# A seven-layer kernel on eight cores: residual rows enter the accumulation banks by identity products, the exponent applies the layer norm's scale and shift, and the gated layer's weights are split four pieces ahead

## The chip, the cores and the metric

The kernel runs on all 8 cores of one Trainium2 chip, two dies of four cores. Each core computes its own 128 of the 1024 rows (tokens), and no core reads what another one computes. TensorE (PE) does the matrix products into 8 PSUM banks, VectorE (DVE), ScalarE (ACT) and GpSimd (POOL) do the elementwise work, SyncE (SP) issues most transfers. The metric is the device time of the slowest core, in microseconds (us).

## The reference, cut to what matters

Four pairs of a cross attention and a feed-forward layer, each with a residual and a layer norm in front. The change touches the seam between the last three:

```python
x = x + _L2_xattn_ref(_layernorm(x), ctx, ctx, mask, Wq, Wk, Wv, Wo)   # rotary attention
x = x + _L2_ffn_ref(_layernorm(x), W_gate, W_up, W_down)               # gated layer, below
x = x + _L3_xattn_ref(_layernorm(x), ctx, ctx)                         # linear attention, below
x = x + _L3_ffn_ref(_layernorm(x), gate_w, gate_z, ...)                # quantised layer

# gated:   (silu(xn @ W_gate.T) * (xn @ W_up.T)) @ W_down.T            width 1376
# linear:  q = softmax(xn, over 8 of each head)   k = softmax(ctx, over tokens)
#          out = q @ (k.T @ v)                    64 heads of width 8
# layernorm(x) = (x - mean) / sqrt(var + 1e-5)
```

## The kernel before, in words

Each core keeps its rows `x_own` (128 x 512, fp32) in SBUF. The program of each engine is written out by hand: every layer is a `Phase` whose functions `scalar`, `vector`, `gpsimd` and `tensor` issue that engine's instructions in order, and a `schedule`, a list of (step, number), sets the order of the steps on all engines alike (`run`, L90). An engine works through its instructions strictly in the order they are written, so one that waits holds up everything behind it.

**Split weights.** The last query weights of the rotary attention and all weights of the gated layer are multiplied as a high and a low part. A piece of 128 x 1024 is loaded by SP (L210) into one of 10 buffers, ACT copies it to a rounded high part (`high`, L218, the instruction at L226), and DVE and POOL subtract to get the low part (`low`, L228, the instruction at L234): DVE the first 5/8 of the columns, POOL the rest. Each part has 4 buffers (`SPLIT`). PE then does three products per 512 columns (L54, L55, L59 in the gate and up steps, L261 to L263 in the down steps) and waits for both low parts first. The gated layer has 18 such pieces: two each for gate 0, up 0, gate 1, up 1, gate 2, up 2, down 0, down 1 and down 2; here they are counted from the first, so that gate 1 begins with the fifth. Its steps are

```python
schedule = [("gate", 0), ("up", 0), ("gate", 1), ("up", 1), ("turn", 0), ("gate", 2), ("up", 2), ("turn", 1), ("down", 0), ("down", 1), ("turn", 2), ("down", 2)]
```

`with_splits` (L248) puts the splitting of a piece `AHEAD` places on around each step: before the change `AHEAD` is 3, and of the two splits that go with a step the first stands ahead of it and the second behind (`before=1`). The first `AHEAD` pieces are split in the step `ahead` at the end of the rotary attention (L896), ahead of its last output products, and of DVE's addition of the attention's output to `x_own` (L1236).

**End of the rotary attention.** DVE: low parts, addition (L1236), statistics (L113 to L115), centring (L136). PE turns the centred rows (L318), ACT copies them (L325), DVE takes their low part (L330) and then computes the row scales `rstd` by Newton steps on 128 x 1 columns (L99 to L109). They are needed first by ACT's Silu of gate 0 (L1528).

**Gated layer.** Gate and up give `hidden` (L1547); `turn` transposes it on PE (L1589), ACT keeps the high part (L1533), DVE the low part (L1551); `down` accumulates into bank 7, `y_ps`. At the end DVE adds the bank to `x_own` (L1557) and normalises it whole (`normalise`: statistics, `rstd`, L123).

**Linear attention.** ACT takes the exponent of the normed rows (L1675). PE multiplies it with the masked key-value product (L1701, 128 x 144 per 128 columns: 128 values, 16 denominators). DVE divides (L1685, L1687) in two halves, PE transposes the result into bank 2 (L1708), DVE adds the bank to `x_own` (L1691), normalises (L123), PE turns the rows (L318), and the quantised layer's bf16 products begin (L1920). ACT's table of functions changes once for Silu, once for this exponent and once back.

Semaphore names that occur below: `x_normed` counts finished norms, `weights_high` the high parts, `f2_...` belongs to the gated layer, `n3_...` to the linear attention; `group_k_ready` and `group_kT_copied` are semaphores of the attention layers that the change uses again.

## Time and profile before

| | us |
|---|---|
| median of 3 runs | 380.28 (378.12, 380.28, 397.15) |
| the profiled execution | 377.09 |
| its spans, cores 0 to 7 | 371.1, 374.1, 367.3, 372.2, 370.6, 375.3, 370.0, 371.2 |
| the profiled core (5): busy PE, DVE, ACT, POOL | 316.6, 229.8, 136.0, 98.2 |

The span runs from a core's first to its last instruction; 377.09 - 375.3 = 1.8 us of the execution's time lie outside it. The page and the rows below are of core 5, the slowest, unless another is named. Stages of core 5 that matter here: the rotary attention ends at about 285 us, the gated layer's products run from 288.7 to 319.1, the linear attention from 319.1 to 332, and the quantised layer from there to 375.3.

### The profile page before, as it was taken

How to read it: one execution, taken by the hardware profiler on the slowest of the kernel's cores; microseconds unless marked ns; L12 is line 12 of the kernel's file. 1: busy time of each engine (PE TensorE's matmuls, PEld its weight loads, DVE VectorE, ACT ScalarE, POOL GpSimd, SP SyncE). 2: the span in 40 equal slices, each digit the busy share in tenths (PEclk: the TensorE clock that was granted, in tenths of full speed). 3: DMA queues.
4: the chain of work that ended last, by engine and by line, in shares of the span. 5: the costliest groups of instructions: out<-in, count | busy, mean ns of one | idle time of the engine just before them, and what ended most of it. 6: DMA issues, size and time to landing. Idle time of an engine off the chain costs nothing.

```text
span 375.3 us, 4846 instructions; the slowest of 8 cores (367.3 to 375.3 us)
## 1 busy us (share of the span) xinstructions
PE 316.6 (84%) x1555; PEld 212.4 (57%) x1555; DVE 229.8 (61%) x654; ACT 136.0 (36%) x356; POOL 98.2 (26%) x118
## 2 busy tenths in 40 slices
PE   0599789896899999998798789999988788459994
PEld 0498747555666656654453546656645575248770
DVE  5746475054875576754445478776648776656773
ACT  3345302133434423433101343434242684017651
POOL 1340400300221111100001422222214579005552
PEclk9999769998999999999989999999999999659997
DMA  7899994859868799998527699999999431910000
GB/s 195 214 300 340 324 327 164 145 146 233 239 157 252 154 235 224 292 267 344 181 79 236 219 219 222 260 298 308 336 278 356 134 127 12 193 22 2 2 0 29
DMA packets 26068, 75.65 MB, mean 202 GB/s; under 512 B 3326, under 2 KB 4122, under 8 KB 26036
## 3 DMA queue, kind: packets, MB, share of 16 engines
q1 hardware_dynamic: 19440, 59.54, 50.1%
q0 software_dynamic: 6080, 15.29, 22.0%
q10 hardware_dynamic: 516, 0.44, 0.4%
q8 instruction: 14, 0.23, 0.2%
q14 instruction: 18, 0.15, 0.1%
HBM read 78.61 MB, written 0.32 MB: 210 GB/s over the span
## 4 chain that ended last, share of the span: by engine, by line
PE 57%; DVE 21%; ACT 7%; issue 6%; DMA 5%; POOL 3%; DVEq 0%; ACTq 0%; POOLq 0%
PE bank L1359 11%; PE bank L1251 8%; DMA sb_weights<-in_a_w 4%; PE bank L1281 4%; PE bank L1320 4%; PE bank L725 3%; PE bank L1350 3%; PE bank L1289 2%; ACT sb_probsT L1869 2%; PE bank L965 2%; PE bank L261 2%; DVE sb_f_gate L1894 2%; PE bank L713 2%; DVE sb_weights_low L234 1%; PE bank L263 1%
## 5 line engine op out<-in xcount | busy, mean ns | idle before, releaser
L1359 PE MATMUL bank<-sb_weights,sb_heads 128*128 128x512 f32 x128 | 60.0, 596 | 2.7 <-DVE sb_heads L1219 0.9
L1251 PE MATMUL bank<-sb_weights,sb_x_normed_turned 128*128 128x512 f32 x88 | 40.7, 594 | 0.7 <-ACT sb_x_normed_turned L325 0.7
L998 POOL TENSOR_TENSOR sb_probs<-sb_probs,sb_a_rtotal 128x256 f32<-128x256 f32 (+1 forms) x16 | 10.8, 672 | 116.7 <-DVE sb_a_rtotal L1208 116.7
L234 DVE TENSOR_TENSOR sb_weights_low<-sb_weights,sb_weights_high 128x640 fp32r<-128x640 f32 (+3 forms) x28 | 32.2, 1180 | 4.5 <-ACT sb_weights_high L226 4.0
L1359 PEld LDWEIGHTS bank<-sb_weights,sb_heads 128*128 128x128 f32 x128 | 22.6, 191 | 21.4 <-issue 18.3
L234 POOL TENSOR_TENSOR sb_weights_low<-sb_weights,sb_weights_high 128x384 fp32r<-128x384 f32 (+2 forms) x18 | 23.8, 1348 | 14.2 <-ACT sb_weights_high L226 14.1
L226 ACT ACTIVATE sb_weights_high<-sb_weights 128x1024 fp32r<-128x1024 f32 (+2 forms) x28 | 26.4, 994 | 0.7 <-PE bank L263 0.7
L1920 PEld LDWEIGHTS bank<-sb_f_x_part,sb_wide_weights 128*128 128x128 bf16 x336 | 22.1, 106 | 7.4 <-issue 3.5
L1068 ACT ACTIVATE sb_qT<-bank 128x512 f32<-128x512 f32 x16 | 9.6, 597 | 41.9 <-PE bank L1289 41.9
L1920 PE MATMUL bank<-sb_f_x_part,sb_wide_weights 128*128 128x128 bf16 x336 | 23.2, 233 | 0.7 <-ACT sb_f_x_part L1858 0.7
L1251 PEld LDWEIGHTS bank<-sb_weights,sb_x_normed_turned 128*128 128x128 f32 x88 | 15.6, 190 | 13.9 <-issue 12.9
L1097 ACT ACTIVATE sb_probs<-bank,sb_a_nbias 128x128 f32<-128x128 f32 x32 | 11.3, 366 | 24.0 <-DVE sb_a_nbias L1205 24.0
L1016 POOL TENSOR_TENSOR sb_q_rows<-sb_a_q_cos,sb_a_q_sin 128x512 f32<-128x512 f32 x8 | 10.1, 1259 | 33.6 <-DVE sb_a_q_sin L1161 33.6
L1952 PE MATMUL bank<-sb_wide_weights,sb_f_hidden 128*128 128x512 f32 x28 | 16.2, 662 | 2.3 <-DVE sb_f_hidden L1903 2.3
L1281 PE MATMUL bank<-sb_wide_weights,sb_a_x_turned_swapped 128*128 128x256 f32 x64 | 16.0, 394 | 0.8 <-ACT sb_a_x_turned_swapped L1032 0.8
L965 PE MATMUL bank<-sb_wide_weights,sb_ctx_turned_own 128*128 128x256 f32 x64 | 15.2, 385 | 1.5 <-issue 1.5
L703 PE MATMUL bank<-sb_l_x_high,sb_l_ctx_parts 128*128 128x512 f32 x12 | 7.2, 601 | 10.7 <-POOL sb_l_x_low L487 10.7
L1281 PEld LDWEIGHTS bank<-sb_wide_weights,sb_a_x_turned_swapped 128*128 128x128 f32 x64 | 12.7, 201 | 5.9 <-issue 2.9
L1894 DVE SCALAR_TENSOR_TENSOR sb_f_gate<-bank,sb_f_scales,sb_f_gate 128x128 f32<-128x128 f32 x42 | 14.7, 350 | 1.5
L1204 DVE TENSOR_REDUCE sb_a_max<-bank 128x4 f32<-128x512 f32 x8 | 5.5, 691 | 15.2 <-PE bank L1320 15.0
L597 DVE TENSOR_REDUCE sb_l_nbias<-bank 128x1 f32<-128x512 f32 x12 | 8.1, 688 | 10.2 <-PE bank L704 10.2
L965 PEld LDWEIGHTS bank<-sb_wide_weights,sb_ctx_turned_own 128*128 128x128 f32 x64 | 11.8, 190 | 3.4 <-issue 1.9
(299 smaller groups left out, 670.6 us busy)
## 6 DMA issues: line engine op xcount, KB each, us to landing
sb_weights<-in_a_w SPq DMA_DIRECT2D x72, 512.0 KB, 12.5
sb_wide_weights<-in_a_w SPq DMA_DIRECT2D x8, 512.0 KB, 12.6
sb_wide_weights<-in_f_down POOLq DMA_DIRECT2D x7, 512.0 KB, 15.1
sb_wide_weights<-f_minus_down_zeros POOLq DMA_DIRECT2D x7, 512.0 KB, 11.2
sb_wide_weights<-in_f_gate_up POOLq DMA_DIRECT2D x7, 512.0 KB, 13.7
sb_wide_weights<-f_minus_gate_up_zeros POOLq DMA_DIRECT2D x7, 512.0 KB, 10.2
sb_weights<-in_f_down SPq DMA_DIRECT2D x5, 512.0 KB, 5.0
sb_weights<-in_f_gate SPq DMA_DIRECT2D x4, 512.0 KB, 11.8
```

Source lines behind the costliest of these rows:

```text
L226: act.activation(self.hi[k % SPLIT][piece.rows, piece.cols], self.raw[n % RAW][piece.rows, piece.cols], ACT.Copy).then_inc(self.s_high, 1)
L234: eng.tensor_tensor(self.lo[k % SPLIT][r, c], self.raw[n % RAW][r, c], self.hi[k % SPLIT][r, c].bitcast(F32), ALU.subtract).then_inc(self. ...
L725: last = pe.matmul(o_ps[:, r * P + b * C:r * P + (b + 1) * C], pT[s % 2][:, k, :], ctxT[min(t, 1)][:, k, b * C:(b + 1) * C], start=(k == 0 ...
L965: last = pe.matmul(pair_ps[pair][:, at:at + KV], m.ctxT_own[:, k, :], wkv[:, g * PIECE + k * KV:g * PIECE + (k + 1) * KV], start=(k == 0), ...
L1097: last = act.activation(prob[:, j, :], s_ps[:, j * KEYS:(j + 1) * KEYS], ACT.Exp, bias=nb[:, j:j + 1], accum_out=tot[:, j:j + 1])
L1251: last = pe.matmul(q_ps[g][:, :], m.xT[:, k, :], w[:, i * D:(i + 1) * D], start=(k == 0), stop=(k == KT - 1))
L1281: last = pe.matmul(kv_ps[:, 0:KV], rows, w[:, k * KV:(k + 1) * KV], start=(k == 0), stop=(k == KT - 1))
L1320: last = pe.matmul(s_ps[:, at * KEYS:(at + 1) * KEYS], qT[:, b, 2 * hp:2 * hp + 2, :].rearrange("p h r -> p (h r)"), kT[:, 0, b * C:(b + 1 ...
L1359: last = pe.matmul(y_ps[:, :], o[:, h, :, :].rearrange("p b r -> p (b r)"), w[:, i * D:(i + 1) * D], start=(g == 0 and h == 0), stop=(g == ...
L1894: ins = ve.scalar_tensor_tensor(a, ps, scale, a, ALU.mult, ALU.add)
L1920: last = pe.matmul(ps[:, g * P:(g + 1) * P], gu[:, t, c:c + P], xp[i][:, g, :], start=start and g == 0 and i == parts[0], stop=stop and g ...
L1952: last = pe.matmul(y_ps[:, :], hid[:, w, :], wd[:, t, :], start=(t == 0), stop=(t == QT - 1))
```

## The change

It does four things.

1. `AHEAD` is 4, and both splits of a step stand behind it (`before` left at 0).
2. The gated layer's DVE addition (L1557) is gone: PE adds `x_own` to bank 7 by a product of `x_own`'s rows with the identity, first in `down` 0, ahead of its waits. DVE takes the statistics from the bank. ACT copies the bank back to `x_own` after DVE has read it.
3. DVE no longer writes the normed rows (L123) there. It computes one column `shift` = -mean x rstd, and ACT's exponent reads `x_own` with `scale=rstd` and `bias=shift`.
4. In the linear attention the rows enter bank 2 by an identity product too, the four transposes (L1708) become ordinary products with the identity that accumulate on it, DVE takes the statistics from the bank (no addition at L1691) and ACT copies the bank to `x_own`.

```diff
-AHEAD = SPLIT - 1
+AHEAD = SPLIT
...
-def row_statistics(m, ve, order, x):
+def row_statistics(m, ve, order, x, read=None):
     order.link(ve.bn_stats(m.stats[:, :], x))
+    if read:
+        ve.sem_inc(*read)
     order.link(ve.bn_aggr(m.mean_var[:, :], m.stats[:, :]))
...
-        ph.schedule = m.stream.with_splits(schedule, pieces, before=1)
+        ph.schedule = m.stream.with_splits(schedule, pieces)
...
         ve.wait_ge(s_y, len(chunks))
-        order.link(ve.tensor_tensor(m.x_own[:, :], m.x_own[:, :], y_ps[:, :], ALU.add))
-        normalise(m, ve, order, m.xn[:, :], m.x_own[:, :]).then_inc(m.s_xn, 1)
+        beside.vector_last(ve, order)
...
         def down(c):
+            if c == 0:
+                pe.matmul(y_ps[:, :], m.ident[:, :], m.x_own[:, :], start=True, stop=False)
             pe.wait_ge(s_hTl, c + 1)
...
+    def rows_scaled(ve, order):
+        row_statistics(m, ve, order, before.y_ps[:, :], (s_stat, 1))
+        row_scales(m, ve, order)
+        ve.scalar_tensor_tensor(shift[:, :], m.mean_var[:, 0:1], -1.0, m.rstd[:, :], ALU.mult, ALU.mult).then_inc(m.s_xn, 1)
...
     def scalar(act):
 
+        act.wait_ge(s_stat, base + 1)
+        act.activation(m.x_own[:, :], before.y_ps[:, :], ACT.Copy).then_inc(s_own, 1)
+        act.wait_ge(s_own, base + 1)
         act.wait_ge(m.s_xn, normed(6))
-        act.activation(eq[:, :], m.xn[:, :], ACT.Exp).then_inc(s_eq, 1)
+        act.activation(eq[:, :], m.x_own[:, :], ACT.Exp, scale=m.rstd[:, 0:1], bias=shift[:, 0:1]).then_inc(s_eq, 1)
+        act.wait_ge(s_stat, base + 2)
+        act.activation(m.x_own[:, :], y_ps[:, :], ACT.Copy).then_inc(s_own, 1)
...
         ve.wait_ge(s_y, 1)
-        order.link(ve.tensor_tensor(m.x_own[:, :], m.x_own[:, :], y_ps[:, :], ALU.add))
-        normalise(m, ve, order, m.xn[:, :], m.x_own[:, :]).then_inc(m.s_xn, 1)
+        row_statistics(m, ve, order, y_ps[:, :], (s_stat, 1))
+        row_scales(m, ve, order)
+        ve.wait_ge(s_own, base + 2)
+        scaled_rows(m, ve, m.xn[:, :], m.x_own[:, :]).then_inc(m.s_xn, 1)
...
+        pe.wait_ge(s_own, base + 1)
+        pe.wait_ge(s_kvm, 2)
+        pe.matmul(y_ps[:, :], m.ident[:, :], m.x_own[:, :], start=True, stop=False)
         pe.wait_ge(s_eq, 1)
-        pe.wait_ge(s_kvm, 2)
...
-            last = pe.transpose(y_ps[:, k * P:(k + 1) * P], y[:, k, :, :].rearrange("p h e -> p (h e)"), m.ident[:, :])
+            last = pe.matmul(y_ps[:, k * P:(k + 1) * P], y[:, k, :, :].rearrange("p h e -> p (h e)"), m.ident[:, :], start=False, stop=(k == KT - 1))
```

The order of the built programs differs at three places that matter. Line numbers of the changed program are 2 or more higher.

VectorE at the end of the rotary attention, before. `weights_6` to `weights_8` are the gated layer's first three pieces, `weights_9` the fourth; bank 7 holds the attention's output:

```order
L234 TENSOR_TENSOR sb_weights_low_2<-sb_weights_6,sb_weights_high_2 128x640 [waits weights_high]
L234 TENSOR_TENSOR sb_weights_low_3<-sb_weights_7,sb_weights_high_3 128x640 [waits weights_high]
L234 TENSOR_TENSOR sb_weights_low_0<-sb_weights_8,sb_weights_high_0 128x640 [waits weights_high]
L1236 TENSOR_TENSOR sb_x_own<-sb_x_own,bank7 128x512 [waits group_projected]
L113 BN_STATS sb_ln_stats<-sb_x_own 128x6 [waits vector_order]
L114 BN_AGGR sb_ln_mean_var<-sb_ln_stats 128x2 [waits vector_order]
L115 TENSOR_SCALAR sb_ln_var<-sb_ln_mean_var 128x1 [waits vector_order]
```

and now:

```order
L236 TENSOR_TENSOR sb_weights_low_2<-sb_weights_6,sb_weights_high_2 128x640 [waits weights_high]
L236 TENSOR_TENSOR sb_weights_low_3<-sb_weights_7,sb_weights_high_3 128x640 [waits weights_high]
L236 TENSOR_TENSOR sb_weights_low_0<-sb_weights_8,sb_weights_high_0 128x640 [waits weights_high]
L236 TENSOR_TENSOR sb_weights_low_1<-sb_weights_9,sb_weights_high_1 128x640 [waits weights_high]
L1238 TENSOR_TENSOR sb_x_own<-sb_x_own,bank7 128x512 [waits group_projected]
L113 BN_STATS sb_ln_stats<-sb_x_own 128x6 [waits vector_order]
L116 BN_AGGR sb_ln_mean_var<-sb_ln_stats 128x2 [waits vector_order]
L117 TENSOR_SCALAR sb_ln_var<-sb_ln_mean_var 128x1 [waits vector_order]
```

The fourth piece's low part has moved from behind the row scales (L109) to ahead of the addition to `x_own`. ACT's fourth high part and POOL's part of it move with it, on ACT from behind `sb_x_turned_high` to ahead of the copy `sb_n3_kT`.

VectorE in the gated layer around the second `turn`, before. `weights_0` and `weights_1` are here the two pieces of down 1, `sb_f2_hiddenT_low<-bank6` is the low part of the second turn, without which PE can't begin down 1:

```order
L234 TENSOR_TENSOR sb_weights_low_3<-sb_weights_9,sb_weights_high_3 128x640 [waits weights_high]
L1547 SCALAR_TENSOR_TENSOR sb_f2_hidden<-bank3,sb_ln_rstd,sb_f2_silu_0 128x352 [waits f2_up,f2_silu]
L234 TENSOR_TENSOR sb_weights_low_0<-sb_weights_0,sb_weights_high_0 128x640 [waits weights_high]
L1551 TENSOR_TENSOR sb_f2_hiddenT_low<-bank6,sb_f2_hiddenT_high 128x512 [waits f2_hiddenT_high]
L234 TENSOR_TENSOR sb_weights_low_1<-sb_weights_1,sb_weights_high_1 128x640 [waits weights_high]
L234 TENSOR_TENSOR sb_weights_low_2<-sb_weights_2,sb_weights_high_2 128x640 [waits weights_high]
```

and now:

```order
L236 TENSOR_TENSOR sb_weights_low_3<-sb_weights_9,sb_weights_high_3 128x640 [waits weights_high]
L1550 SCALAR_TENSOR_TENSOR sb_f2_hidden<-bank3,sb_ln_rstd,sb_f2_silu_0 128x352 [waits f2_up,f2_silu]
L236 TENSOR_TENSOR sb_weights_low_0<-sb_weights_0,sb_weights_high_0 128x640 [waits weights_high]
L236 TENSOR_TENSOR sb_weights_low_1<-sb_weights_1,sb_weights_high_1 128x640 [waits weights_high]
L1554 TENSOR_TENSOR sb_f2_hiddenT_low<-bank6,sb_f2_hiddenT_high 128x512 [waits f2_hiddenT_high]
L236 TENSOR_TENSOR sb_weights_low_2<-sb_weights_2,sb_weights_high_2 128x640 [waits weights_high]
```

The second piece of down 1 now stands ahead of the turned low part. The same swap happens at the first turn, and on ACT at both.

ScalarE from the end of the gated layer to the quantised layer, before. `sb_v_rows` is the buffer that holds the exponent:

```order
L226 ACTIVATE sb_weights_high_3<-sb_weights_3 96x512 [waits f2_y,weights_3_loaded]
L1533 ACTIVATE sb_f2_hiddenT_high<-bank5 128x256 [waits f2_hidden_turned]
L1533 ACTIVATE sb_f2_hiddenT_high<-bank5 96x128
L1675 ACT_TABLE_LOAD
L1675 ACTIVATE sb_v_rows<-sb_x_normed 128x512 [waits x_normed]
L1858 ACTIVATE sb_f3_x_part_0<-bank0 128x512 [waits x_turned]
```

and now:

```order
L228 ACTIVATE sb_weights_high_3<-sb_weights_3 96x512 [waits f2_y,weights_3_loaded]
L1536 ACTIVATE sb_f2_hiddenT_high<-bank5 128x256 [waits f2_hidden_turned]
L1536 ACTIVATE sb_f2_hiddenT_high<-bank5 96x128
L1687 ACTIVATE sb_x_own<-bank7 128x512 [waits group_k_ready]
L1690 ACT_TABLE_LOAD [waits x_normed]
L1690 ACTIVATE sb_v_rows<-sb_x_own,sb_n3_shift,sb_ln_rstd 128x512 [waits group_kT_copied]
L1692 ACTIVATE sb_x_own<-bank2 128x512 [waits group_k_ready]
L1879 ACTIVATE sb_f3_x_part_0<-bank0 128x512 [waits x_turned]
```

Two copies into `sb_x_own` have come in, and the table load ahead of the exponent, which waited for nothing, now carries the wait for `x_normed`, that is for DVE's `shift`.

## Rows read from the trace of the kernel before

**Rows 1.** The page, its slices of 9.4 us: granted TensorE clock in tenths.
```profile
PEclk9999769998999999999989999999999999659997
```

**Rows 2.** Chain of waits, core 5, 262 to 345 us: start, us, what.
```profile
280.88 4.17 DVE sb_weights_low L234 x3
...
293.22 0.69 ACT sb_f_silu L1528
293.91 0.95 ACT sb_weights_high L226
294.93 1.64 POOL sb_weights_low L234
```

**Rows 3.** Timeline, core 5, end of the rotary attention: start, us, engine, line.
```profile
279.17 2.94 ACT L226 ACTIVATE sb_weights_high<-sb_weights 128x1024 fp32r<-128x1024 f32 x3
...
280.29 4.07 POOL L234 TENSOR_TENSOR sb_weights_low<-sb_weights,sb_weights_high 128x384 fp32r<-128x384 f32 x3 [2.63 <-ACT sb_weights_high L226]
...
280.94 3.70 PE L1359 MATMUL bank<-sb_weights,sb_heads 128*128 128x512 f32 x8 [0.91 <-DVE sb_heads L1219]
```

**Rows 4.** Timeline, core 5, SyncE's issues before the attention's end.
```profile
263.76 5.70 SPq L210 DMA_DIRECT2D sb_weights<-in_f_up  x2
```

**Rows 5.** Line 210's own view, 255 to 305 us: issue to landing.
```profile
DMA to landing us min/median/max: 3.6/7.4/16.3
```

**Rows 6.** Timeline, core 5, first products of the gated layer.
```profile
289.67 1.01 POOL L234 TENSOR_TENSOR sb_weights_low<-sb_weights,sb_weights_high 128x384 fp32r<-128x384 f32 x1 [5.31 <-ACT sb_weights_high L226]
289.72 0.98 DVE L105 SCALAR_TENSOR_TENSOR sb_rsqrt_tmp<-sb_rsqrt_half,sb_ln_rstd 128x1 f32<-128x1 f32 x1
...
290.93 0.22 DVE L105 SCALAR_TENSOR_TENSOR sb_rsqrt_tmp<-sb_rsqrt_half,sb_ln_rstd 128x1 f32<-128x1 f32 x1
...
291.63 0.16 DVE L109 SCALAR_TENSOR_TENSOR sb_ln_rstd<-sb_rsqrt_tmp,sb_ln_rstd 128x1 f32<-128x1 f32 x1
...
291.92 1.28 ACT L1528 ACT_TABLE_LOAD   x1 [2.33 <-DVEq L1541]
291.93 0.83 DVE L234 TENSOR_TENSOR sb_weights_low<-sb_weights,sb_weights_high 128x640 fp32r<-128x640 f32 x1
...
296.71 0.47 PE L54 MATMUL bank<-sb_weights_high,sb_x_turned_high 128*128 128x512 f32 x1 [2.24 <-POOL sb_weights_low L234]
```

**Rows 7.** Timeline, core 5, second turn and first down products.
```profile
307.01 6.33 POOL L234 TENSOR_TENSOR sb_weights_low<-sb_weights,sb_weights_high 128x384 fp32r<-128x384 f32 x4 [1.40 <-ACT sb_weights_high L226]
...
307.20 0.60 PE L1589 MATMUL bank<-sb_ident,sb_f_hidden 128*128 128x128 f32 x4
...
308.79 0.47 PE L261 MATMUL bank<-sb_weights_high,sb_f_hiddenT_high 128*128 128x512 f32 x1 [0.99 <-POOL sb_weights_low L234]
...
310.81 0.68 DVE L1551 TENSOR_TENSOR sb_f_hiddenT_low<-bank,sb_f_hiddenT_high 128x512 fp32r<-128x512 f32 x1
...
311.41 1.04 DVE L234 TENSOR_TENSOR sb_weights_low<-sb_weights,sb_weights_high 128x640 fp32r<-128x640 f32 x1
...
311.92 0.47 PE L261 MATMUL bank<-sb_weights_high,sb_f_hiddenT_high 128*128 128x512 f32 x1
```

**Rows 8.** Timeline, core 5, gated layer's end and the linear attention's start.
```profile
319.13 0.69 DVE L1557 TENSOR_TENSOR sb_x_own<-sb_x_own,bank 128x512 f32<-128x512 f32 x1 [2.46 <-PE bank L263]
...
322.77 0.55 DVE L123 TENSOR_SCALAR sb_x_normed<-sb_x_own,sb_ln_mean_var,sb_ln_rstd 128x512 f32<-128x512 f32 x1
323.35 0.63 ACT L1675 ACTIVATE sb_v_rows<-sb_x_normed 128x512 f32<-128x512 f32 x1 [6.02 <-DVE sb_x_normed L123]
...
324.04 2.29 PE L1701 MATMUL bank<-sb_n_kv_heads,sb_v_rows 128*128 128x144 f32 x8 [4.94 <-ACT sb_v_rows L1675]
```

**Rows 9.** Timeline, core 5, last two transposes of the linear attention.
```profile
327.30 0.69 PE L1708 MATMUL bank<-sb_ident,sb_probsT 128*128 128x128 f32 x2 [0.27 <-DVE sb_probsT L1687]
```

**Rows 10.** Windows, core 5: length; PE, PEld, DVE, ACT, POOL busy; granted clock; DMA.
```profile
332.26:339.30 7.04, 6.35 (x54) 5.95 (x55) 2.79 (x6) 3.18 (x7) 0.72 (x1) 0.50 0.01 2
```

**Rows 11.** Windows, core 3, same columns, first products of gate 1.
```profile
294.00:298.00 4.00, 4.00 (x12) 3.11 (x11) 3.13 (x4) 0.48 (x1) 4.00 (x3) 0.57 0.72 246
```

14 lines of the change are left out of this document (10 added, 4 removed).

## The prediction

> **What bounds the kernel now.** I read the page first, then the chain of waits from 262 us on, then the timelines where that chain leaves PE. The page has PE busy for 84% of the span, so what counts is where PE stands still, or runs at half clock. The chain shows four such places in the stretch that the change touches. At 280.88 us DVE's three low parts lie on it, ahead of the addition to `x_own`. At 293.22 it goes over ACT's Silu, then the fifth piece's high part behind it on ACT, then POOL's low part of that piece [rows 2]. PE waits 2.24 us there, until 296.71 [rows 6]. A shorter wait ends at 308.79, and from 319.13 on the two short layers are a chain of single instructions in which PE mostly waits [rows 7, 8]. The clock is the page's last hint: it is full nearly everywhere, and half from about 321 us to 339, over the linear attention and the first quantised tile [rows 1, 10].
>
> **The change, part by part.**
>
> *A, four pieces ahead.* On DVE a fourth low part now stands ahead of the addition. The third ends at 285.05 (280.88 + 4.17 [rows 2]); PE's products that the addition also waits for end at 284.64 [rows 3], so every ns of the fourth is on the path. Its cost: at least 0.83 us, as the fourth takes at 291.93 where POOL is idle; or 4.17 / 3 = 1.39 us, as the three took beside POOL [rows 2, 6]. POOL is then at its own fourth part (its three end at 284.36 [rows 3]), so I take 1.3 us.
> The gain comes at the row scales. In the trace DVE's first Newton step takes 0.98 us instead of 0.22, and ends just after POOL's 1.01 us on the fourth piece, which began right before it [rows 6]. With that part done earlier the step takes 0.22: 0.76 us saved, on the path, since the table load at 291.92 starts on the scales. Silu and the fifth high part follow it, and that fifth piece, not the fourth, is what PE waits for. Its place behind Silu is the same in the new order, so the wait does not go; it shortens from 2.24 to about 1.7, because PE starts 1.3 us later and the piece comes only 0.54 later. **A costs +0.54**, with bounds 0.83 - 0.76 = +0.07 and 1.39 - 0.76 = +0.63.
> ACT's fourth high part fits: the three end at 282.11 (279.17 + 2.94 [rows 3]), and its load was issued by 269.46 and lands a median 7.4 us later [rows 4, 5]. Behind it on ACT wait the copy `sb_n3_kT` and the copy of the turned rows, both due after 285 us.
>
> *B, the swap at the second turn.* DVE's low part of the turned rows ended at 311.49, and PE began down 1 at 311.92 [rows 7]. Ahead of it now stands the second piece of down 1, 1.04 us as it ran at 311.41, or up to 1.39 beside POOL. Less the slack of about 0.4 us: at least 0.83 - 0.4 = +0.4, at most +1.0. **B costs +0.7.** PE's transposes of the third turn come that much later, and everything behind them. At the first turn the same swap costs nothing: down 0, which needs that low part, waits until 308.79 for another reason [rows 7], over 2 us later.
> The identity product of down 0 is free. It can start behind the transposes that end at 307.80; two of the records that took 3.70 us by eight [rows 3, 7] are 0.93 us; PE would have waited until 308.79, for POOL. Were that wait gone, it would cost those 0.93 us.
>
> *C, end of the gated layer up to the exponent.* The bank was final at 319.13, PE's products began at 324.04: 4.91 us [rows 8]. Gone: the addition, and the rows' norm at 322.77, 0.58 us up to ACT's start. The statistics read PSUM instead of SBUF; the addition read PSUM too and took 0.69 us for the same 512 columns, so I cost the difference at nothing. New: the semaphore instruction between statistics and aggregate, 0.1 us (the one there is: 291.92 less 291.79, where the scales' last step ends [rows 6]); `shift`, a column operation like those of 0.22 us [rows 6]; and the table load. In the trace it ran under the wait: ACT stood idle 6.02 us ahead of the exponent, with the table there [rows 8]. Now it carries the wait for `shift`, as the load at 291.92 carried that for the row scales, and ran after them. That is 1.28 us, and its Silu began 0.02 later. With the addition at 0.73 (0.69 and the 0.04 to the next start) and `shift` at 0.24, it is -0.73 - 0.58 + 0.10 + 0.24 + 1.30 = **+0.33**, between +0.1 and +0.5. ACT's copy (the exponent over as many columns takes 0.63 us) and the identity product (0.93) lie in DVE's 2.9 us of column work, 322.77 less 319.13 less 0.73. The hardware's price by the Trainium skill is higher: "ScalarE: Activation LUTs", section What ACT_TABLE_LOAD costs, adds about 1380 ns of drain to the 1283 ns of a table load, which would put C at +1.7 and the sum 1.4 higher. The trace speaks against it: Silu started 0.02 us after its load's end.
>
> *D, the linear attention's end.* Two transposes take 0.69 us [rows 9]; an ordinary fp32 product of 144 columns takes 2.29 / 4 = 0.57 us at this clock [rows 8], of 128 columns 0.51. The last pair then takes 1.02: +0.33, and up to +0.69 if it takes double; I take +0.4. The first pair ends before the second's input is there. The addition goes (-0.73), the semaphore instruction comes (+0.1). ACT's copy back has DVE's column work to hide in. **D gives -0.23**, between -0.4 and +0.1.
>
> **The sum**: +0.54 + 0.70 + 0.33 - 0.23 = +1.3 us, bounds 0.07 + 0.4 + 0.1 - 0.4 = +0.2 and 0.63 + 1.0 + 0.5 + 0.1 = +2.2. Against the profiled execution's 377.09 that is 378.4. The runs shown have 378.12 and 380.28 besides, and one far off at 397.15; the mean of the three near ones is 378.5, their median 378.1, and the table's median is the upper of them, 380.28. I start from 378.5 and predict **379.8 us**.
>
> **The rivals.**
>
> *R1, the clock stays up or comes back* (8%). PE's long rest from 319.1 to 324.0 now has an identity product in it, and after 324.04 the ordinary products follow each other for over 4 us where transposes left gaps. Half the time of the slow products would come back: 2.29 / 2 + 0.69 / 2 [rows 8, 9], and half of the 6.35 us that PE is busy until 339.30 [rows 10], together 4.7 us at most; 379.8 - 4.7 = 375.1. Against it: PE still rests about 4 us for the second norm, right ahead of the quantised layer, and one product of 0.93 us does little in a rest of 5. "TensorE: Matmul & The Clock Gate", Part 4 of the Trainium skill, says that transposes do not count as activity for the clock as products do, which would help this rival; here the clock stayed half over the transposes, and over the products at 324 too.
>
> *R2, the table load hides after all* (7%), if the chip starts it before the wait. C becomes -0.97, the sum 0.0: 378.5. Against it stands the load at 291.92.
>
> *R3, four ahead removes PE's waits* at 296.7 and 308.8 (4%), as the edit means to: -2.24 - 0.99 against the sum, 376.6. It needs the fifth piece ahead of Silu on ACT, and the order has it behind.
>
> *R4, slower by over 2%: the clock falls ahead of the gated layer* (5%, a third of it beyond 2%). PE's rest from 284.64 to 288.7 holds only short bursts, and A makes it 1.3 us longer. Core 3 shows what such a rest does: right after the same wait at gate 1 its clock stood at 0.57 over 4 us, 1.7 us lost [rows 11]. A fall of that size costs +1.7 at most, as the wait at gate 1 hides part: 381.5. If it lasts as long as the one in rows 1, some 17 us, the gated layer loses up to 8.5 us less the 1.7 of wait: 379.8 + 6.8 = 386.6. Past 2% it needs about 16 us at half clock. The shorter wait at gate 1 speaks the other way: cores such as 3 may keep their clock there.
>
> *R5, the fourth piece comes late* (3%): with the longest landing, 16.3 us after 269.46, it is there at 285.8, and ACT's high part, DVE and POOL start 3.7 us late: 383.5.
>
> **How the numbers follow.** The forecast, a small loss inside the noise, has 73%. The range takes in the bounds of the sum, R2, R3, most of R1, and the 1.7 us of R4, plus what the three near runs differ by (3.2 us): 376.3 to 384.0. A difference under 2% (7.6 us) is what a measurement of this kernel cannot tell from none. Only the far end of R4 passes it on one side (2 of R4's 5%, and as much for what I have not seen), and R1 alone does not reach it on the other (2% for the unseen). So faster 0.02, same 0.94, slower 0.04.
>
> **What would show it.** In the profile of the changed kernel: four low parts of DVE, 5.5 us, ahead of the addition; all Newton steps at 0.22; PE's wait at gate 1 near 1.7; down 1 starting on DVE's turned low part, after a wait of some 0.7; the table load after `shift`, and 5.2 us from the bank's last product to L1701's successor; the addition gone in both layers. Wrong would make it: the table load ahead of `shift` (R2), a granted clock of 1.0 between 324 and 332 (R1), 0.5 between 288 and 300 (R4), or ACT idle ahead of its fourth high part (R5).

## The result and the profile after

The changed kernel took **383.11 us** (median of 20 runs, 379.70 to 402.43), the kernel before 380.74 us in the runs beside it (20 runs, 376.97 to 398.99). The ratio is **1.0082, with a 95% interval of 1.0055 to 1.0108**: about 3.1 us slower, and clear of zero. The forecast was no change, on a sum of +1.3 us. In some executions neighbouring pairs of cores, and in most experiments one whole die, stand at a granted clock of 0.81 for 37 to 159 us, so the experiments below compare the four cores of the other die.

The profiled execution has spans of 375.2 to 380.9 us. Two rows of its page, of core 0 (the second to be laid beside [rows 1]):

```profile
PE 321.8 (84%) x1563; PEld 216.1 (57%) x1563; DVE 228.0 (60%) x652; ACT 137.3 (36%) x358; POOL 99.0 (26%) x118
...
PEclk9999679998999999999899999989997899768999
```

PE's share is what it was. New is the dip to 7 and 8 in the slices around 290 us, at the head of the gated layer, where [rows 1] shows 9s.

The four places of the prediction, in the timeline of core 0 after (start us, length us, engine, line, operation, out<-in, count, idle before and releaser). First the end of the rotary attention and the first products of the gated layer:

```profile
282.83 5.61 POOL L236 TENSOR_TENSOR sb_weights_low<-sb_weights,sb_weights_high 128x384 fp32r<-128x384 f32 x4 [2.64 <-ACT sb_weights_high L228]
283.34 5.79 DVE L236 TENSOR_TENSOR sb_weights_low<-sb_weights,sb_weights_high 128x640 fp32r<-128x640 f32 x4
283.47 3.70 PE L1361 MATMUL bank<-sb_weights,sb_heads 128*128 128x512 f32 x8 [0.91 <-DVE sb_heads L1221]
...
289.05 0.68 DVE L1238 TENSOR_TENSOR sb_x_own<-sb_x_own,bank 128x512 f32<-128x512 f32 x1
...
291.44 1.11 PE L320 MATMUL bank<-sb_ident,sb_x_normed 128*128 128x128 f32 x4 [1.98 <-DVE sb_x_normed L138]
...
293.24 0.79 PE L54 MATMUL bank<-sb_weights_high,sb_x_turned_high 128*128 128x512 f32 x1 [0.69 <-ACT sb_x_turned_high L327]
...
294.26 0.22 DVE L105 SCALAR_TENSOR_TENSOR sb_rsqrt_tmp<-sb_rsqrt_half,sb_ln_rstd 128x1 f32<-128x1 f32 x1
...
295.70 1.28 ACT L1531 ACT_TABLE_LOAD   x1 [2.52 <-DVEq L1544]
...
298.26 0.69 ACT L1531 ACTIVATE sb_f_silu<-bank,sb_ln_rstd 128x512 f32<-128x512 f32 x1 [1.28 <-PE bank L59]
```

PE's last product for the addition ends at 287.17 (283.47 + 3.70), and the addition starts at 289.05, 1.88 us later; in the kernel before it was 0.33 us on every core [rows 2, 3]. It is 1.88 on cores 2, 4, 5 and 6 too, but 1.35, 1.25 and 1.30 us on cores 1, 3 and 7: there ACT waited 0.67 to 0.89 us for a load ahead of a high part, and DVE's low parts ran in part without POOL's beside them (0.82 us for one, not 1.6). The Newton step is back to 0.22 us, as predicted, and the table load could let Silu start at 296.98. But Silu waits 1.28 us more, now for PE: its products of 512 columns take 0.63 to 0.79 us instead of 0.40 to 0.50. The windows of the same core say why (columns as in [rows 10]):

```profile
290.70:297.50 6.80, 5.38 (x14) 4.11 (x15) 3.25 (x15) 1.88 (x2) 0.00 (x0) 0.50 0.79 277
```

The granted clock was at half for 6.8 us, from before the turn of the rows to the last products of gate 0. The same stands on cores 2, 4, 5, 6 and 7 (3.4 or 6.8 us, from 284.4 to 290 us on); only cores 1 and 3 have none. In the kernel before no core has it there; three of its cores (3, 6 and 7) stand at half for 3.4 us one step later, behind the wait at gate 1, which costs them 1.0 us (23.43 to 23.46 us from gate 1 to the bank's end, not 22.43). That fall is on no core of the changed kernel.

Then the second turn, where the swap stands:

```profile
314.80 2.71 DVE L236 TENSOR_TENSOR sb_weights_low<-sb_weights,sb_weights_high 128x640 fp32r<-128x640 f32 x2
...
317.44 0.68 DVE L1554 TENSOR_TENSOR sb_f_hiddenT_low<-bank,sb_f_hiddenT_high 128x512 fp32r<-128x512 f32 x1
...
318.17 0.50 PE L263 MATMUL bank<-sb_weights_high,sb_f_hiddenT_high 128*128 128x512 f32 x1 [1.11 <-DVE sb_f_hiddenT_low L1554]
```

Two low parts of 1.36 us each now stand ahead of DVE's turned low part, and PE waits 1.11 us for it. And the way to the exponent:

```profile
325.26 0.70 DVE L113 BATCH_NORM_STATS2 sb_ln_stats<-bank 128x6 f32<-128x512 f32 x1 [2.47 <-PE bank L265]
...
328.29 0.16 DVE L1639 SCALAR_TENSOR_TENSOR sb_n_shift<-sb_ln_mean_var,sb_ln_rstd 128x1 f32<-128x1 f32 x1
328.52 1.28 ACT L1690 ACT_TABLE_LOAD   x1 [1.88 <-DVE sb_n_shift L1639]
329.82 0.81 ACT L1690 ACTIVATE sb_v_rows<-sb_x_own,sb_n_shift,sb_ln_rstd 128x512 f32<-128x512 f32 x1
330.69 2.29 PE L1722 MATMUL bank<-sb_n_kv_heads,sb_v_rows 128*128 128x144 f32 x8 [2.86 <-ACT sb_v_rows L1690]
```

The table load stands on the path, behind `shift`, with 0.02 us between it and the exponent. The exponent takes 0.81 us; from normed rows, with neither scale nor shift, it took 0.63 [rows 8]. From the bank's end to PE's products it is 5.43 us, and was 4.91.

The timelines of all cores add up like this. From the addition on, and apart from the clock, the intervals are the same to 0.05 us on each core (us; the last row is what a fall of the clock adds):

| stretch | before | after | difference | predicted |
|---|---|---|---|---|
| PE's last product to the addition | 0.33 | 1.88 (five cores; 1.25 to 1.35 on three) | +1.55 (+0.92 to +1.02) | +1.3 |
| addition to gate 1, clock full | 11.74 | 10.99 | -0.75 | -0.76 |
| gate 1 to the end of the gated bank, clock full | 22.42 | 23.48 | +1.06 | +0.7 |
| bank's end to the linear layer's products | 4.90 | 5.43 | +0.53 | +0.33 |
| from there to the quantised layer | 10.03 | 9.96 | -0.07 | -0.23 |
| sum | | | **+2.3** | **+1.3** |
| addition to gate 1, where the clock fell | 11.74 | 11.84 to 12.97 | +0.85 to +2.0 over 10.99 | 5% chance |

### The profile page after: what moved, and what is told of

It reads as the page before. It is cut to its first block, busy times and chain, and to the rows that moved or that the text cites. A ratio compares the mean times of both kernels' runs of the same rounds, so it can differ in the third digit from the quotient of the medians.

```text
span 380.9 us, 4866 instructions; the slowest of 8 cores (375.2 to 380.9 us)
## 1 busy us (share of the span) xinstructions
PE 321.8 (84%) x1563; PEld 216.1 (57%) x1563; DVE 228.0 (60%) x652; ACT 137.3 (36%) x358; POOL 99.0 (26%) x118
## 4 chain that ended last, share of the span: by engine, by line
PE 56%; DVE 21%; ACT 7%; issue 6%; DMA 5%; POOL 3%; DVEq 0%; ACTq 0%; POOLq 0%
PE bank L1361 11%; PE bank L1253 8%; DMA sb_weights<-in_a_w 4%; PE bank L1283 4%; PE bank L1322 4%; PE bank L727 3%; PE bank L1352 3%; DVE sb_weights_low L236 3%; PE bank L1291 2%; ACT sb_probsT L1890 2%; PE bank L967 2%; DVE sb_f_gate L1915 2%; PE bank L715 1%; PE bank L54 1%; PE bank L1452 1%
## 5 line engine op out<-in xcount | busy, mean ns | idle before, releaser
L1361 PE MATMUL bank<-sb_weights,sb_heads 128*128 128x512 f32 x128 | 60.8, 603 | 4.2 <-DMA sb_weights<-in_a_w 2.4
L236 DVE TENSOR_TENSOR sb_weights_low<-sb_weights,sb_weights_high 128x640 fp32r<-128x640 f32 (+3 forms) x28 | 33.4, 1225 | 6.1 <-ACT sb_weights_high L228 5.8
L236 POOL TENSOR_TENSOR sb_weights_low<-sb_weights,sb_weights_high 128x384 fp32r<-128x384 f32 (+2 forms) x18 | 24.7, 1404 | 15.9 <-ACT sb_weights_high L228 15.7
L1973 PE MATMUL bank<-sb_wide_weights,sb_f_hidden 128*128 128x512 f32 x28 | 15.3, 627 | 2.4 <-DVE sb_f_hidden L1924 2.3
L1221 DVE COPY sb_heads<-bank 128x256 f32<-128x256 f32 x16 | 6.0, 419 | 13.3 <-PE bank L1361 9.6
```

The lines of the kernel that those rows point to most:

```text
L236: eng.tensor_tensor(self.lo[k % SPLIT][r, c], self.raw[n % RAW][r, c], self.hi[k % SPLIT][r, c].bitcast(F32), ALU.subtract).then_inc(self. ...
L1361: last = pe.matmul(y_ps[:, :], o[:, h, :, :].rearrange("p b r -> p (b r)"), w[:, i * D:(i + 1) * D], start=(g == 0 and h == 0), stop=(g == ...
L1973: last = pe.matmul(y_ps[:, :], hid[:, w, :], wd[:, t, :], start=(t == 0), stop=(t == QT - 1))
```

## The experiments

There are sixteen runs: fourteen other kernels, the changed kernel once more (`k12`), and one of the fourteen once more (`k14_again`). Each was timed with the kernel before beside it on the same chip. A difference is that of the mean span of four cores of one die, with the standard error: for the first twelve over 8 executions of the kernel and 10 or 11 of the kernel before; for the last four of die 0, over 8 (`k5`), 6 of 7 (`k14_again`; with the seventh it is -3.6), 6 (`k16`) and 14 of 16 (`k17`), against 15 of 17 of the kernel before. The next columns are of the profiled execution, as in the table above: how much later than in the kernel before the addition comes behind PE's last product, and the time from the addition to the quantised layer (in the kernel before 49.48 us, a mean over its cores; 49.1 where its clock did not fall at gate 1). Both together are called the chain below. The last column says behind which step the clock fell, and on how many cores.

| kernel | measured, us | addition late | addition to quantised layer | clock at half in the gated layer |
|---|---|---|---|---|
| `k1_ahead_only` | +2.8 +- 0.5 | +1.55 | 50.80 | gate 0, 4 of 4 |
| `k2_rows_only` | 0.0 +- 0.4 | 0 | 50.59 | gate 1, 4 of 4 |
| `k3_table_early` | +1.1 +- 0.5 | +1.55 | 50.21 | gate 0, 4 of 4 |
| `k4_four_ahead_old_place` | +0.2 +- 0.6 | +1.55 | 48.28 | gate 0, 4 of 4 |
| `k9_kept_busy_gate` | +2.2 +- 0.4 | +1.55 | 49.72 | none |
| `k10_fourth_after_add` | +1.7 +- 0.4 | 0 | 50.86 | gate 1, 1 of 4 |
| `k11_four_ahead_no_swap` | +1.8 +- 0.5 | +1.55 | 50.06 | gate 0, 4 of 4 |
| `k12_changed_again` | +3.2 +- 0.4 | +1.55 | 50.91 | gate 0, 4 of 4 |
| `k17_changed_low_after_add` | 0.0 +- 0.5 | 0 | 49.83 | none |
| `k8_kept_busy_linear` | -2.4 +- 0.4 | 0 | 48.42 | gate 1, 2 of 4 |
| `k13_before_kept_busy` | -0.9 +- 0.4 | 0 | 48.66 | gate 1, 4 of 4 |
| `k15_three_ahead_busy` | -2.9 +- 0.5 | 0 | 47.08 | gate 1, 2 of 4 |
| `k5_rows_table_early` | -1.1 +- 0.7 | 0 | 48.63 | gate 1, 6 of 8 |
| `k14_four_old_place_busy` | -4.1 +- 0.5 | +1.55 | 44.45 | none |
| `k14_again` | -3.9 +- 0.5 | +1.55 | 44.34 | none |
| `k16_low_after_add` | -3.9 +- 0.5 | 0 | 45.75 | none |

**The parts of the change, one at a time.** `k1_ahead_only` is the kernel before with these two edits of the change; `k2_rows_only` is the changed kernel without them.

```
-AHEAD = SPLIT - 1
+AHEAD = SPLIT
...
-        ph.schedule = m.stream.with_splits(schedule, pieces, before=1)
+        ph.schedule = m.stream.with_splits(schedule, pieces)
```

> The kernel before with the four-ahead splitting alone (AHEAD = 4, both splits of a step behind it). Theory 1, waits in the chain: the time from the addition at the end of the rotary attention to the quantised layer's first product grows by 1.04 us at the second turn and shrinks by 0.76 at the row scales, the addition itself comes 1.0 us later against PE's last product of the attention, together +1.3 us; where the longer rest lets the clock fall ahead of gate 0, up to 1.7 us more. Expected against before: +1.3 to +2.5 us. Theory 2, the clock: most of the measured +3.1 us comes from granted clock (half clock around gate 0, and a level of 0.81 on a die over the last 100 us), brought by the extra PE work of the row parts; then this kernel is within 1.5 us of before, and no core shows 0.81.

> The changed kernel with the splitting as before (AHEAD = 3, first split of a step ahead of it): identity products, exponent with scale and shift, ACT's copies. Theory 1: +0.53 us at the gated layer's end (table load behind the shift) and -0.07 at the linear attention's end, so +0.5 us against before, and the waits at gate 1 and down 1 as before. Theory 2: the extra products bring the 0.81 level and falls of the clock, +2 us or more, with 0.81 in some core's record.

With four ahead alone the kernel is 2.8 us slower, with the rows' parts alone 0.0. The chain of `k2_rows_only` has +0.46 from the exponent and the linear layer's end, and half clock at gate 1 on four cores of four instead of three of eight, together +1.1; its runs show neither, and why the two disagree stays open. So the loss is in the first part: 1.55 - 0.75 + 1.06 = +1.86 by its intervals. That the rest of the 2.8 is the clock's is argued here, and measured with `k9_kept_busy_gate` below.

`k3_table_early` is the changed kernel with a one-column exponent put ahead of ScalarE's copy back of the rows, which loads the table while PE still works:

```
+        act.activation(warm[:, :], nb[:, 0:1], ACT.Exp)
         act.wait_ge(s_stat, base + 1)
```

> The changed kernel with one exponent of a single column put on ACT ahead of its first copy back, so that the table load runs while ACT waits for the bank. Theory 1: 5.43 us from the gated layer's last product to L1701's successor become 4.15, and the time is 1.28 us under the changed kernel's, +1.8 us against before. Rival: the load was hidden by something else that ends as late (the copy back or the semaphores); then the gain is under 0.5 us.

It came to +1.1, which is 2.1 +- 0.6 under `k12_changed_again` (on another chip, so each against its own runs of the kernel before). Its own timeline, core 2, gives the term exactly:

```profile
313.56 1.28 ACT L1686 ACT_TABLE_LOAD   x1
...
316.65 0.70 DVE L113 BATCH_NORM_STATS2 sb_ln_stats<-bank 128x6 f32<-128x512 f32 x1 [2.46 <-PE bank L265]
...
319.94 0.81 ACT L1691 ACTIVATE sb_v_rows<-sb_x_own,sb_n_shift,sb_ln_rstd 128x512 f32<-128x512 f32 x1 [1.91 <-DVE sb_n_shift L1639]
```

From statistics to exponent it is 3.29 us, 4.56 in the changed kernel: 1.27 us for the load. The rest of the 2.1 is not explained by it, and the error is 0.6. The copy back at 317.44, between the two, did not drop the table.

**Which half of "four ahead".** `k4_four_ahead_old_place` is the changed kernel with `before=1` put back and `AHEAD = SPLIT` kept, so every later split comes one place earlier than in either kernel.

> The changed kernel with AHEAD = 4 but the first split of each step ahead of it again (before=1). Theory 1: the high part five pieces on now stands ahead of Silu 0 on ACT and can't start until its buffer's use by gate 0 is over, so gate 1's wait may shrink or vanish (up to -1.5 us), and DVE's low part of the second turn stands behind one split more or as now, so down 1's start is the test: if its wait of 1.2 us stays, the swap is due to four ahead and not to the place. Expected: between the changed kernel and 2.5 us less. Rival: ACT waits for gate 0's first half ahead of Silu 0 and delays it, no gain.

It is level with the kernel before, within 0.6 us, a larger gain on the changed kernel than the 2.5 us at most that was expected. Its addition is as late, its clock falls as in the changed kernel, and it makes both good: PE's wait at gate 1 is gone on all four cores, and the one at down 1 is 0.36 to 0.38 us, not 1.1, so from the addition to the quantised layer it needs 48.28 us where the changed kernel needs 50.91 (`k12`). What makes four ahead cost more than it gains in the changed kernel is that each later piece is then split no earlier than before. `k10_fourth_after_add` and `k11_four_ahead_no_swap` take the change apart once more: three ahead with the new order behind the addition, and four ahead with the old one.

```
-        ph.ahead = lambda: range(first, first + AHEAD)
-        ph.schedule = m.stream.with_splits(schedule, pieces)
+        ph.ahead = lambda: range(first, first + AHEAD - 1)
+        ph.schedule = [("split", first + AHEAD - 1)] + m.stream.with_splits(schedule, pieces)
```

> The changed kernel, with the fourth gated piece split behind the addition (three ahead of it, as before), all else in the new order. Theory 1: the addition follows TensorE's last product by 0.33 us again (1.35 us in the changed kernel), the clock does not fall ahead of the first gate product, and what is left is the later first down product (+1.0 us), the longer exponent (+0.5), the linear layer's end (-0.1) and the row scales that do not wait for the fourth low part (-0.76 to 0): +0.7 to +1.5 us over the kernel before. Rival (the loss sits in the new order behind the addition alone): +2.5 to +3.1 us.

> The changed kernel with four pieces split ahead of the addition, but behind it the old order (the second turn's swap undone). Theory 1: the first down product ends as in the kernel before (3.13 us from the first to the second down chunk, 4.31 us in the changed kernel); the addition is 1.0 us late, the row scales 0.76 us early, the row parts cost 0.46 us, and the clock falls ahead of the first gate product (1.3 us): +2.0 us over the kernel before. Rival (the swap carries the loss): +0.7 us.

Neither edit carries the loss alone: +1.7 and +1.8, against +3.2 of `k12_changed_again` on the same chip. With the swap undone PE starts down 1 without a wait, and the kernel is 1.4 +- 0.6 us faster (1.06 by the table's intervals). In `k10_fourth_after_add` the addition is on time and the clock stays full up to the first gate product, but POOL's share of the fourth piece is back beside the row scales, and with it the slow Newton step (core 5):

```profile
283.72 1.00 POOL L236 TENSOR_TENSOR sb_weights_low<-sb_weights,sb_weights_high 128x384 fp32r<-128x384 f32 x1 [5.31 <-ACT sb_weights_high L228]
283.77 0.98 DVE L105 SCALAR_TENSOR_TENSOR sb_rsqrt_tmp<-sb_rsqrt_half,sb_ln_rstd 128x1 f32<-128x1 f32 x1
```

So the 0.76 us of the prediction hangs on POOL's part of the fourth piece. `k17_changed_low_after_add` is the test: it is the changed kernel, with DVE's low part of the fourth piece behind the row scales, and ScalarE's and POOL's parts left ahead.

```
-                for k in gated.ahead():
+                for k in list(gated.ahead())[:-1]:
                     m.stream.low(ve, "vector", k)
...
         row_scales(m, ve, order)
         ve.sem_inc(s_scales, 1)
+        m.stream.low(ve, "vector", list(ph.ahead())[-1])
```

> The changed kernel, with VectorE's low part of the fourth gated piece (1.30 us) moved from ahead of the addition to behind the row scales; ScalarE's high copy of that piece and GpSimd's share stay ahead. Theory 1 (the low part alone delays the addition, and the longer rest lets the clock fall): the addition follows TensorE's last product by 0.33 us again, 1.88 us in the changed kernel, no fall of the clock ahead of the first gate product, row scales and silu on time (0.76 us early); left are the later down product (1.0), the exponent (0.5) and the end of the linear layer (-0.1): +0.7 us over the kernel before. Rival (ScalarE's high copy holds up the turn of the keys, and with it the addition's end): +2.3 to +3.1 us as in the changed kernel.

Core 4:

```profile
279.99 4.25 DVE L236 TENSOR_TENSOR sb_weights_low<-sb_weights,sb_weights_high 128x640 fp32r<-128x640 f32 x3
280.13 3.70 PE L1361 MATMUL bank<-sb_weights,sb_heads 128*128 128x512 f32 x8 [0.91 <-DVE sb_heads L1221]
...
284.16 0.68 DVE L1238 TENSOR_TENSOR sb_x_own<-sb_x_own,bank 128x512 f32<-128x512 f32 x1
...
290.37 0.83 DVE L236 TENSOR_TENSOR sb_weights_low<-sb_weights,sb_weights_high 128x640 fp32r<-128x640 f32 x1
```

The addition is 0.34 us behind PE again, all Newton steps take 0.22 us, no core has half clock in the gated layer, and the ratio to the kernel before is **1.0001 (0.9956 to 1.0046)**, where the changed kernel has 1.0082. One DVE instruction, moved by 6 us, is most of the whole loss. The +0.74 that its chain still has over 49.1 us (+0.35 over 49.48) is inside the interval. The rival, ScalarE's high copy, is out: it stayed where it was.

**The clock ahead of the gated layer.** `keep_busy` issues so many products of the identity with itself, 128x128, into a bank that nobody reads. `k9_kept_busy_gate` is the changed kernel with twelve of them in PE's rests there; `k12_changed_again` is the changed kernel with nothing altered.

```
+            keep_busy(m, pe, 9)
         turn_tokens(m, pe, layer + 1, 0)
...
+        keep_busy(m, pe, 3)
         pe.wait_ge(m.s_xT, turned(5))
```

> The changed kernel with 12 products of the identity with itself in TensorE's rests ahead of the gated layer: 9 ahead of the turn of the rows, 3 between the turn and the first gate product. Theory 1 (the fourth piece makes TensorE rest 1.0 us longer ahead of the layer, and the clock falls there): no fall of the granted clock between the addition and the second gate chunk, the stretch from the first gate product to the silu at 3.8 us on every core, and the whole 1.3 us nearer to the kernel before than the changed kernel: +1.8 us over the kernel before. Rival (the clock's part of the loss has nothing to do with this rest): the falls stay on most cores, +3.1 us.

> The changed kernel once more, unaltered, to have it beside the next three. Theory 1: +3 us over the kernel before; the granted clock at 0.50 for 3.4 to 6.8 us around the first gate product on most cores, and no core at 0.81 for the whole rest of the span if that level was the first execution's own. Rival (the changed program itself brings the 0.81): it stands again on one core or more from the gated layer to the end.

The same window of core 4 of each, `k9_kept_busy_gate` first, then `k12_changed_again` (columns as in [rows 10]):

```profile
284.00:290.00 6.00, 5.31 (x36) 4.05 (x35) 5.83 (x11) 0.60 (x1) 2.83 (x2) 1.00 0.79 229
```

```profile
284.00:290.00 6.00, 5.31 (x17) 4.19 (x17) 2.10 (x10) 2.51 (x4) 0.00 (x0) 0.72 0.52 207
```

With the rest filled, the clock stayed full on all four cores, and the addition came to quantised layer in 49.72 us instead of 50.91. Measured +2.2 against +3.2: the clock's part is 1.0 us, with 0.5 of error; from the addition to gate 1 it is 10.98 us against a mean of 12.08, so 1.1. What is left, +2.2, is the +2.3 of the table. As for the 0.81 that four cores of the first profile held: kernels without the change's parts have it as well (`k13_before_kept_busy` for 41 to 47 us), and `k12_changed_again` has none on die 1, so it is not the change's. Over all profiles the pattern has two exceptions. With DVE's fourth low part ahead of the addition and the rest unfilled, the clock fell to half 1.5 to 4.6 us behind the addition on 26 of 28 cores (six profiles); with that part behind it, on 0 of 52 (nine profiles; on core 7 of `k17_changed_low_after_add` it was at half ahead of the addition, from 289.2 to 292.6 us, with the addition at 293.8); with it ahead and the rest filled, on 0 of 16. The exceptions, cores 1 and 3 of the first profile, are among the three on which the addition was only 0.92 to 1.02 us later; on the third, core 7, the clock did fall.

**The clock of the linear-attention layer.** The same helper in the rests of that layer. First with groups of 8, 14, 14 and 3 products, three ahead, and the early table load; then in the kernel before, with nothing else; then with the groups cut to fit, 6, 6, 14 and 3 (in `linear_attention`'s `tensor`).

```
+        keep_busy(m, pe, 6)
         pe.wait_ge(s_own, base + 1)
...
+        keep_busy(m, pe, 6)
         pe.wait_ge(s_eq, 1)
...
+        keep_busy(m, pe, 14)
         turn_tokens(m, pe, 7, 0)
+        keep_busy(m, pe, 3)
```

> Three ahead in the old order, both row parts, the exponent's table loaded ahead of the first copy back, and 39 products of the identity with itself (128x128, into a bank that nobody reads) in TensorE's rests of the linear-attention layer: 8 ahead of the identity product, 14 ahead of the wait for the exponent, 14 ahead of the turn of the rows, 3 behind it. Theory 1 (the clock falls since TensorE rests): the granted clock stays at 1.0 through that layer and into the first products of the quantised layer, which stood at 0.50 for 14 to 17 us; the products there and the first quantised ones go at their full rate, worth 2 to 3 us, and the early table load 1.3 us less the 0.46 us of the row parts: 3 to 4 us under the kernel before. Rival (the clock does not answer to such products, or falls all the same): the extra products run at half clock in the waits, 0.30 us each instead of 0.15, and the 14 ahead of the turn outlast their wait of 3.6 us by 0.6 us: 0.2 us under the kernel before to 0.6 us over it.

> The kernel before, with 36 products of the identity with itself in TensorE's rests of the linear-attention layer (19 ahead of the wait for the exponent, 14 ahead of the turn of the rows, 3 behind it; one takes 0.235 us at full clock) and nothing else changed. Theory 1: the half clock of that layer is the rests' doing, and the extra products keep it at 1.0: the products of that layer (0.8 us) and the clock's return in the quantised layer give 1.6 us to 2.0 us under the kernel before. Rival (what the kernel with three ahead gained with such products came from the early table load and the rows): no change, or +0.5 us where the products outlast a wait.

> Three ahead in the old order, the row parts, the early table load, and the extra products of the linear layer cut to what its rests hold: 6, 6, 14 and 3 in place of 8, 14, 14 and 3, of which the second group outlasted its wait by 1.4 us. Theory 1: 1.4 us faster than with the longer groups, which was 2.4 us under the kernel before: 3.8 us under it, with the granted clock at 1.0 from the gated layer's last product into the quantised layer. Rival (the clock needs the longer groups): it falls again there, and the time is 0.8 us under the kernel before.

> Three ahead in the old order, both row parts, the exponent's table loaded ahead of the first copy back, and no extra products. Theory 1: row parts +0.46 us, table load -1.27 us: 0.8 us under the kernel before, with the clock at 0.50 in the linear layer as before; the kernel with extra products beside it owes the other 2.1 us of its 2.9 us to the clock. Rival (the early load alone shortens the rests so far that the clock holds): 2 to 3 us under the kernel before.

The kernel before on core 4, and `k13_before_kept_busy` on the same core:

```profile
320.00:330.00 10.00, 4.75 (x19) 3.20 (x20) 5.73 (x21) 0.60 (x1) 0.00 (x0) 0.50 0.46 90
330.00:337.00 7.00, 7.00 (x74) 6.76 (x72) 3.63 (x10) 4.40 (x11) 1.28 (x3) 0.62 0.00 0
```

```profile
320.00:330.00 10.00, 7.30 (x62) 6.27 (x61) 6.09 (x22) 1.23 (x2) 0.00 (x0) 1.00 0.64 126
330.00:337.00 7.00, 5.88 (x82) 4.65 (x80) 3.90 (x11) 4.71 (x13) 2.09 (x4) 1.00 0.01 2
```

The half clock of that layer is gone, on every core of every kernel with such products. From the gated bank's end to the quantised layer it takes 13.48 us instead of 14.93, and 39.9 from there to the end instead of 40.65. The time moved by -0.9 only, under the expected 1.6 to 2.0: the 3.4 us of half clock at gate 1, which three of eight cores of the kernel before had, came on all four (23.3 to 23.5 us from gate 1 to the bank's end, for 22.42). Why, I did not find. `k8_kept_busy_linear` gave -2.4, with 1.4 us of it thrown away where 14 products ran past the exponent; cut to fit, `k15_three_ahead_busy` gave -2.9 of the expected -3.8. `k5_rows_table_early`, the same without the products, gave -1.1, the early table's part; the products' is then 1.8, with an error of 0.9, as the two ran on different chips.

**Both together.** `k14_four_old_place_busy` has four ahead, `before=1`, the early table load, and the products in all rests; `k16_low_after_add` moves DVE's fourth low part behind the row scales as well.

> The changed kernel with the splits at their old place (one piece ahead of each step, four pieces ahead of the addition), the exponent's table loaded early, and products of the identity with itself in TensorE's rests: 9 ahead of the turn in front of the gated layer and 3 behind it, and in the linear layer 6, 6, 14 and 3. Theory 1: addition +1.0 us, from the addition to the exponent 1.3 us shorter than the kernel before with that order alone and 0.4 us more where the clock no longer falls, early table -1.27, rows +0.5, clock held in the linear layer -2.0: 3.5 us under the kernel before. Rival (its gain behind the addition only makes up for the fall, and the extra products take it back): 1 to 2 us under it.

> The kernel with four ahead, the splits at their old place, the early table load and the extra products in all rests, once more, beside the others. Theory 1: 4 us under the kernel before, with no fall of the clock from the addition to the quantised layer. Rival: the gain was that run's own; 1 to 2 us under it.

> The kernel with four ahead, the splits at their old place, the early table load and the extra products in all rests, and with VectorE's low part of the fourth piece moved from ahead of the addition to behind the row scales. Theory 1: the addition 1.55 us earlier, and up to 1.3 us of it lost again where VectorE gets to the next low parts later: between 0.3 and 1.5 us faster than with that low part ahead, so 4.4 to 5.6 us under the kernel before. Rival (the low part is needed before the second half of the first up product, and TensorE waits for it): no faster than with it ahead, 4.1 us or less under the kernel before.

`k14_again`, core 0:

```profile
277.32 5.79 DVE L236 TENSOR_TENSOR sb_weights_low<-sb_weights,sb_weights_high 128x640 fp32r<-128x640 f32 x4
...
283.27 2.17 PE L326 MATMUL bank<-sb_ident 128*128 128x128 f32 x18
...
288.50 1.06 ACT L228 ACTIVATE sb_weights_high<-sb_weights 128x1024 fp32r<-128x1024 f32 x1 [1.80 <-PE bank L59]
...
289.58 1.28 ACT L1538 ACT_TABLE_LOAD   x1
...
292.35 0.39 PE L54 MATMUL bank<-sb_weights_high,sb_x_turned_high 128*128 128x512 f32 x1
...
294.39 0.47 PE L54 MATMUL bank<-sb_weights_high,sb_x_turned_high 128*128 128x512 f32 x1 [0.52 <-POOL sb_weights_low L236]
```

Gate 1 starts at 292.35 without a wait, where it waited 2.24 us [rows 6], and comes 9.3 us behind the addition, not 11.74; only its second piece is waited for, 0.52 us. The reason is in the two ACT rows: with `before=1` and four ahead, the fifth piece's high part (288.50) stands ahead of Silu's table load (289.58), which is what R3 of the prediction asked for. The kernel is 4.1 and 3.9 us under the kernel before in two sets on two chips.

`k16_low_after_add` is no faster, as its rival said, but not for the rival's reason. It wins the 1.55 ahead of the addition and loses 1.35 behind it (gate 1 at 10.66), and the loss is all ahead of gate 0. Core 4:

```profile
287.93 2.17 PE L326 MATMUL bank<-sb_ident 128*128 128x128 f32 x18
287.98 0.49 DVE L138 TENSOR_SCALAR sb_x_normed<-sb_x_own,sb_ln_mean_var 128x512 f32<-128x512 f32 x1
...
289.94 0.60 PE L320 MATMUL bank<-sb_ident,sb_x_normed 128*128 128x128 f32 x4
```

The centred rows are there at 288.47, but the nine products that nobody reads began only at 287.93 and hold PE until 289.9: the turn comes 3.8 us behind the addition, 2.38 in `k14_again`. From the first gate product to gate 1 both need 5.59 us, so DVE's late low part costs nothing there. With fewer such products this order may be faster than any kernel here; that was not run. The ratio of `k16_low_after_add` to the kernel before is **0.9883 (0.9820 to 0.9946)**, from four runs and seven. Both orders beat the kernel before and the changed kernel.

## Why the prediction was wrong

The forecast was no change, at +1.3 us; measured was +3.1 us. Its mechanisms stood where it put them, but each of the terms A to D came out dearer than its value, and a fall of the clock that happened on most cores had been given 5%. (The time itself, 379.8, started from 378.5, where twenty runs have a median of 380.74: 2.2 us of the 3.3 by which it fell short are that start, not the change.)

- **A, ahead of the addition: +1.55, predicted +1.3, bounds 0.83 to 1.39.** Outside the bounds on five cores, and within them on the three whose loads came late (+0.92 to +1.02). On the five the fourth part made the group grow from 4.25 to 5.79 us, 1.54 by itself, where the three had a mean of 1.39 and I took less. That all of it lies on the path was right. The gain at the row scales is the predicted 0.76, but it is POOL's part that brings it, and `k17_changed_low_after_add` has it without DVE's. The wait at gate 1 shortened to 1.48 on core 1 after. I had written 1.7, but 2.24 + 0.54 - 1.3 is 1.48 by my own terms.
- **R4, the clock falls ahead of the gated layer: given 5%, happened on six of eight cores.** This is the step that failed. I saw that PE's rest grew by 1.3 us, and cores 6, 7 and 3 of the kernel before had shown what one wait of 2.24 us does. Both pointed to a rest at the edge. The price, "+1.7 at most, as the wait at gate 1 hides part", was about right: 0.85 to 2.0, and 1.0 in the time. With it likely instead of rare, the forecast was +1.3 + 1 even by my own terms. The sentence that pointed the other way came true as well: no core fell at gate 1, where three of eight had.
- **B: +1.06, predicted +0.7, bounds 0.4 to 1.0.** Each piece took 1.36 us on DVE there, not the 1.04 of the one row I read in [rows 7]; the upper bound, from the mean of the three in [rows 2], was the value to take. The identity product was free, as said; it ended 0.18 us before POOL's part, so it had less room than I gave it.
- **C: +0.53, predicted +0.33.** The exponent's start is +0.34, right to 0.01. The exponent itself takes 0.81 us with a scale and a shift from SBUF and 0.63 without. I had costed its new operands at nothing, and its longer run is the miss of 0.19. By the Trainium skill, "ScalarE: Activation LUTs", section What ACT_TABLE_LOAD costs, a load costs about 1380 ns of drain besides; the trace disagrees here, as the prediction had said: the exponent began 0.02 us behind its load, and moving the load away brought 1.27 us.
- **D: -0.07, predicted -0.23.** Products in place of transposes cost 0.53 us (3.99 to 4.52), and I had taken 0.4; the addition's going gave 0.61.
- **R1, the clock comes back in the linear layer: 8%, and it did on three cores for a part** (core 0 has 6.8 us at half from 328.2 and again from 338.4, where the kernel before has 17.1 in one piece). Ahead of the quantised layer it brought 0.4 us on core 6 and nothing on the other two. **R2** did not happen, **R3** did not, as the fifth piece stood behind Silu. **R5** happened in small, and with the other sign: cores 1, 3 and 7 show ACT waiting 0.67 to 0.89 us for a load ahead of a high part, and their additions were sooner than on the others, not later, as DVE and POOL then ran less side by side.
- **The judgement.** With +1.3 as the sum I gave 94% to no change, since a difference of under 2% could not be told. Twenty runs of each told it to 0.3%, about 1 us, and the sum was already beyond that. The four misses of A to D, +0.25, +0.36, +0.20 and +0.16, all point one way: in A, B and D I took a price under the dearest that the rows allowed, and in C I costed the new operands at nothing without a row for it.

## What to carry to other kernels

An instruction may go ahead of a join only if the other side of the join is late by that much; here PE's products and DVE's low parts ended 0.4 us apart, and the fourth low part went straight on the path, whatever it freed later. Look at each engine's share of a moved step apart: ScalarE's and POOL's parts were free ahead of the addition and brought the whole gain, and DVE's brought most of the loss. Before lengthening a rest of TensorE, look whether any core of the profile already loses its clock after a rest near it; where the rests are fixed, a few products that nobody reads are worth trying, sized so that the last one ends before its wait does, and sized again when the rest changes: nine that fitted one rest cost 1.4 us in `k16_low_after_add`, where it was 1.55 us shorter.
